# Cross-attention block: lag of two chunks, q formed from x, and new program orders

### What is the reference?

```python
def reference(x, ctx, ...):
    # cross-attention, one head of width 256
    q = layernorm(x) @ Wq + bq
    k, v = ctx @ Wk + bk, ctx @ Wv + bv
    x = x + softmax(q @ k.T * 256 ** -0.5) @ v
    # self-attention: 4 groups of 64 rows, 16 heads of 16, causal, RMS norm of q and k
    x = x + self_attention(layernorm(x), w_qkv, ln_w) @ w_proj
    # 8 experts, each for a fixed share of the rows, 256 -> 1024 -> 256
    xa = layernorm(z, ln_g, ln_b) @ attn_w + attn_b + z      # z = layernorm(x)
    y = gelu(xa[e] @ w1[e] + b1[e]) @ w2[e] + b2[e]
    return x + gelu(y @ next_w + next_b)
```

### What was edited?

The lag goes from three chunks to two. q is formed directly from x: x is multiplied by Wq, and a product with two rows, (-column sums of Wq, bq) by (mean, std), adds the layer norm's mean and the bias; then Wk is folded in. The matrix Wq Wk^T, the centred x and their copies are gone. Chunk 0 has buffers of its own, and its scores and its weighing are plain f32 products of unsplit operands. Loads are issued in a new order, and the programs of TensorE, ScalarE, VectorE and GpSimd are written out step by step in a new order; `scores` is cut in two parts. Weight loads of the experts are waited for by group of four. Below, the diff cut to its core.

```diff
-    LAG = 3
+    LAG = 2
...
+            c0 = sbuf("c0", [P, JB, D + 2], F32, first_chunk)
+            t0 = sbuf("t0", [P, DC, CHUNK], F32, first_chunk)
+            g32 = sbuf("g32", [P, DC, TOK], F32, early)
+            p32 = sbuf("p32", [P, CHUNK], F32, early)
...
             def load_turned(k):
-                if k >= RAW_RING:
+                if k > RAW_RING:
                     sp.wait_ge(tL_ready[k - RAW_RING], 1)
             def load_ctx(k):
-                if k >= RAW_RING:
-                    sp.wait_ge(cL_ready, k - RAW_RING + 1)
+                if k > RAW_RING:
+                    sp.wait_ge(cL_ready[k - RAW_RING], 1)
...
-            sp.dma_start(xT[:].rearrange("p c i -> p (c i)"), x_turned).then_inc(ld_xT, 16)
-            sp.dma_start(x_sb[:].rearrange("p t d -> p (t d)"), x_rows).then_inc(ld_x, 16)
-            for k in range(RAW_RING):
-                load_turned(k)
-                load_ctx(k)
-            load_turned(3)
-            load_ctx(3)
...
-            load_turned(4)
-            load_ctx(4)
-            load_w1(0)
-            for k in range(5, NC):
-                load_turned(k)
-                load_ctx(k)
-                load_w1(k - 4)
+            load_x_rows()
+            load_x_turned()
+            load_bq()
+            load_turned(0)
+            load_turned(1)
+            load_ctx(0)
+            load_vectors()
+            load_turned(2)
+            load_ctx(1)
+            load_turned(3)
+            load_ctx(2)
+            load_ctx(3)
+            load_turned(4)
+            load_weight(wv_sb, 0, D, ld_wv)
+            load_weight(wproj_sb, 1, D, ld_wproj)
+            load_ctx(4)
+            load_turned(5)
+            load_weight(wqkv_sb, 2, 3 * D, ld_wqkv)
+            load_weight(attnw_sb, 5, D, ld_attnw)
+            load_bv()
+            load_ctx(5)
+            load_turned(6)
+            load_ctx(6)
+            load_w1(0)
+            load_w1(1)
+            load_turned(7)
...
-            warm(bank[5], 8)
+            warm(bank[5], 12)
+            def project_x(e):
+                for c in range(DC):
+                    mm(qx_bank[e][:, 0:TOK], wq_sb[:, c, e * P:(e + 1) * P], xT[:, c], start=(c == 0), stop=False)
+            def minus_sums():
+                for c in range(DC):
+                    last = mm(sums_bank[0:1, 0:D], minus_col[:], wq_sb[:, c], start=(c == 0), stop=(c == DC - 1))
+            def turn_stats():
+                for t in range(TT):
+                    last = mm(tok_bank[0:2, t * P:(t + 1) * P], mean_std[:, t], ident[:], start=True, stop=True)
+            def centre_q(e):
+                mm(qx_bank[e][:, 0:TOK], row_pair[0:2, e * P:(e + 1) * P], tok_pair[0:2, :], start=False,
+                   stop=True).then_inc(qx_done, 1)
+            def fold_k(d):
+                for e in range(DC):
+                    pe.wait_ge(qx_ready[e], 1)
+                    last = mm(g_bank[d][:, 0:TOK], wkT[:, e, d * P:(d + 1) * P], qx[:, e], start=(e == 0),
                               stop=(e == DC - 1))
...
+            def scores_high(n):
+                if k == 0:
+                    pe.wait_ge(ld_turned[0], 16)
+                    for c in range(DC):
+                        pe.wait_ge(g32_ready[c], 1)
+                        last = mm(S_bank[n % 2], g32[:, c, own_rows], t0[:, c], start=(c == 0), stop=(c == DC - 1))
+                    last.then_inc(s_done, 1)
+                    return
...
             def weigh(n, part):
+                if k == 0:
+                    pe.wait_ge(ld_ctx[0], 16)
+                    for b in ((0, 1, 2), (), (3,))[part]:
+                        last = mm(A_bank[n % 2][:, 0:D + 2], p32[:, b * P:(b + 1) * P], c0[:, b], start=(b == 0),
+                                  stop=(b == JB - 1))
...
-            scores(0)
-            bias_scores()
-            scores(1)
-            turn_p(0)
-            for n in range(AHEAD):
-                scores(n + 2)
-                if n == 3:
-                    attn_bias()
-                turn_p(n + 1)
-                for part in range(3):
-                    weigh(n, part)
+            minus_sums()
+            project_x(0)
+            project_x(1)
+            turn_stats()
+            centre_q(0)
+            centre_q(1)
+            fold_k(0)
+            fold_k(1)
+            bias_scores()
+            scores_high(0)
+            scores_high(1)
+            scores_low(1)
+            turn_p(0)
+            scores_high(2)
+            scores_low(2)
+            weigh(0, 0)
+            weigh(0, 2)
+            turn_p(1)
+            scores_high(3)
+            scores_high(4)
+            scores_low(4)
+            turn_p(2)
+            weigh(1, 0)
+            weigh(1, 1)
+            weigh(1, 2)
...
 (VectorE)
-                if n == 6:
-                    centre(wv_sb, 0, wv_centred)
-                if n == 8:
-                    centre(wproj_sb, DC, wproj_centred)
+            top(0)
+            top(1)
+            row_means(wv_sb, 0, ld_wv)
+            top(2)
+            centre(wv_sb, wv_centred)
+            low_p(1)
+            gather(0)
+            top(3)
+            top(4)
+            low_rows(4)
+            low_p(2)
...
+            gather(8)
+            row_means(wproj_sb, DC, ld_wproj)
+            low_p(9)
+            top(12)
+            centre(wproj_sb, wproj_centred)
+            low_p(10)
```

More of the change, by code:

```diff
@@ L14, with perceiver_block @@
 QUAD = 32
-def perceiver_block(nc, x_rows, x_turned, ctx_rows, ctx_turned, wq_turned, wk_turned, vectors, weights, xbv,
-                    next_b, w1, b1, w2, b2, out):
+def perceiver_block(nc, x_rows, x_turned, ctx_rows, ctx_turned, wq_rows, wk_turned, vectors, weights, xbq,
+                    xbv, next_b, w1, b1, w2, b2, out):
     D = xbv.shape[0]
@@ L30, in perceiver_block @@
     NS = len(STEPS)
+    FADES = [sum(1 for k, _ in STEPS[:n + 1] if k) for n in range(NS)]
     STEP_OF = {step: n for n, step in enumerate(STEPS)}
-    AHEAD = STEP_OF[NC - 1, 0] + 1
     XSCALE = float(D) ** -0.5
@@ L86, in perceiver_block @@
         parity = sbuf("parity", [P, 2])
-        vec_sb = sbuf("vec_sb", [P, 5, DC])
-        bq_sb, lnw_sb, lng_sb, lnb_sb, attnb_sb = (vec_sb[:, n] for n in range(5))
+        vec_sb = sbuf("vec_sb", [P, 4, DC])
+        lnw_sb, lng_sb, lnb_sb, attnb_sb = (vec_sb[:, n] for n in range(4))
         lnw_par = sbuf("lnw_par", [P, DC, 2])
@@ L203, in perceiver_block @@
+        ld_wv, ld_wproj, ld_wqkv, ld_attnw, ld_nextw = (
+            sem(n) for n in ("ld_wv", "ld_wproj", "ld_wqkv", "ld_attnw", "ld_nextw"))
         ld_ctx = [sem(f"ld_ctx{k}") for k in range(NC)]
         ld_turned = [sem(f"ld_turned{k}") for k in range(NC)]
[L205 to L214, removed]
+        ld_w1 = [sem(f"ld_w1_{g}") for g in range(EGN)]
@@ new lines, in perceiver_block @@
+        ld_w2 = [sem(f"ld_w2_{g}") for g in range(EGN)]
+        consts, dve_order = sem("consts"), sem("dve_order")
+        warm_ready, xres_ready, masks_ready, lnw_ready = (
+            sem(n) for n in ("warm_ready", "xres_ready", "masks_ready", "lnw_ready"))
+        var_ready, rstd_ready, std_ready, sums_done, sums_ready, tok_done, tok_ready = (
+            sem(n) for n in ("var_ready", "rstd_ready", "std_ready", "sums_done", "sums_ready", "tok_done",
+                             "tok_ready"))
@@ L215, in perceiver_block @@
+        qx_done, g_done, qbk_done, qbk_ready = (sem(n) for n in ("qx_done", "g_done", "qbk_done", "qbk_ready"))
+        qx_ready = [sem(f"qx_ready{e}") for e in range(DC)]
+        g32_ready = [sem(f"g32_ready{d}") for d in range(DC)]
         attn_bias_done, attnw_scaled, wv_centred, wproj_centred = (
@@ L304, in _, with load_x_rows, load_x_turned @@
-            for k in range(5, NC):
-                load_turned(k)
-                load_ctx(k)
-                load_w1(k - 4)
[L308 to L312, removed]
+            def load_x_rows():
+                sp.dma_start(x_sb[:].rearrange("p t d -> p (t d)"), x_rows).then_inc(ld_x, 16)
+            def load_x_turned():
+                sp.dma_start(xT[:].rearrange("p c i -> p (c i)"), x_turned).then_inc(ld_xT, 16)
@@ L313, in _, with load_next_b, load_w1_over_raw, load_b1 @@
+            def load_next_b():
+                sp.dma_start(nextb_sb[:], row(next_b)).then_inc(ld_nextb, 16)
+            def load_w1_over_raw():
+                sp.wait_ge(tL_ready[NC - RAW_RING], 1)
+                sp.wait_ge(pv_done, STEP_OF[0, TT - 1] + 1)
+                load_w1(W1_EARLY)
+            def load_b1(g):
+                for k in range(NC - RAW_RING, NC):
+                    sp.wait_ge(tL_ready[k], 1)
                 sp.dma_start(b1_sb[:, g], b1[g * EG:(g + 1) * EG, :].unsqueeze(1).to_broadcast([EG, QUAD, DFF])
@@ L314, in _, with load_last_w2, load_b2, store @@
                              ).then_inc(ld_b1, 16)
+            def load_last_w2():
+                sp.wait_ge(pv_done, NS)
+                load_w2(E - 1)
```

(262 more changed lines are left out.)

416 lines of the change are left out of this document (207 added, 209 removed).

### What does the profiler show before the change?

One profiled execution on the slowest core, in us unless ns is written; L12 is line 12 of the kernel. 1 busy time (PEld: TensorE's weight loads), 2 busy tenths in 40 slices (PEclk: granted clock), 3 DMA queues, 4 the chain that ended last, 5 costly groups with the idle time before them and its releaser, 6 DMA issues.

```text
span 126.7 us, 2395 instructions
## 1 busy us (share of the span) xinstructions
PE 114.9 (91%) x896; PEld 84.1 (66%) x896; DVE 79.5 (63%) x204; ACT 56.2 (44%) x107; POOL 40.4 (32%) x39
## 2 busy tenths in 40 slices
PE   6979978994999999399989999999989999999990
PEld 2545655884999889298989899678657544435460
DVE  1267168936999999989777646695596634040241
ACT  3146728619668493455664353515518111103011
POOL 6028980707677978060700103013002020000000
PEclk9999999999999999999999999999999999999999
DMA  3999558999999893462899999999822000000002
GB/s 111 362 390 418 211 171 280 404 421 404 420 415 388 307 426 147 105 264 79 204 238 220 301 419 420 414 418 407 351 110 98 27 5 0 0 0 5 0 0 83
DMA packets 8300, 29.90 MB, mean 236 GB/s; under 512 B 865, under 2 KB 2018, under 8 KB 7266
## 3 DMA queue, kind: packets, MB, share of 16 engines
q1 hardware_dynamic: 7858, 29.23, 62.6%
q10 hardware_dynamic: 432, 0.53, 1.2%
HBM read 29.50 MB, written 0.26 MB: 235 GB/s over the span
## 4 chain that ended last, share of the span: by engine, by line
PE 50%; DVE 13%; DMA 13%; ACT 8%; issue 6%; SPq 4%; POOL 4%; ACTq 0%
DMA raw_turned<-in_ctx_turned 13%; PE psum L407 9%; PE psum L501 8%; PE psum L682 6%; PE psum L660 6%; PE psum L537 3%; DVE chunk_max L1014 2%; DVE pL L1024 2%; PE psum L594 2%; POOL t_hl L366 2%; PE psum L469 2%; PE psum L466 2%; PE psum L472 2%; ACT p_sb L842 2%; POOL c_hl L361 2%
## 5 line engine op out<-in xcount | busy, mean ns | idle before, releaser
L361 POOL TENSOR_TENSOR c_hl<-raw_ctx,c_hl 128x1024 fp32r<-128x1024 f32 x8 | 17.7, 2216 | 15.1 <-ACT c_hl L820 15.1
L501 PE MATMUL psum<-c_hl,pH 128*128 128x258 f32 (+1 forms) x128 | 19.4, 293 | 0.0
L842 ACT ACTIVATE p_sb<-psum,shift,score_scale 128x512 f32<-128x512 f32 x16 | 12.4, 778 | 13.5 <-DVE shift L1019 10.8
L501 PEld LDWEIGHTS psum<-c_hl,pH 128*128 128x128 f32 x128 | 16.5, 189 | 0.1
L392 POOL TENSOR_TENSOR root<-base,neg_half 128x1 f32<-128x1 f32 (+1 forms) x8 | 4.7, 584 | 34.6 <-DVE base L1091 13.9
L407 PE MATMUL psum<-ident,p_sb 128*128 128x128 f32 x64 | 10.0, 278 | 5.2 <-ACT p_sb L842 3.1
L1024 DVE TENSOR_TENSOR pL<-psum,pH 128x512 fp32r<-128x512 f32 x16 | 11.0, 686 | 4.7 <-ACT pH L852 4.7
L366 POOL TENSOR_TENSOR t_hl<-raw_turned,t_hl 128x1024 fp32r<-128x1024 f32 x5 | 11.9, 2384 | 5.8 <-ACT t_hl L814 5.6
L407 PEld LDWEIGHTS psum<-ident,p_sb 128*128 128x128 f32 x64 | 7.4, 142 | 8.9 <-ACT p_sb L842 7.2
L814 ACT ACTIVATE t_hl<-raw_turned 128x1024 fp32r<-128x1024 f32 x8 | 8.4, 1054 | 8.6 <-DMA raw_turned<-in_ctx_turned 7.4
L852 ACT ACTIVATE pH<-psum 128x512 fp32r<-128x512 f32 x16 | 9.5, 593 | 5.9 <-PE psum L407 5.9
(11 more groups left out here) (168 smaller groups left out, 215.8 us busy)
## 6 DMA issues: line engine op xcount, KB each, us to landing
over_t<-in_L_ffn_w SPq DMA_DIRECT2D x5, 1024.0 KB, 14.4
over_c<-in_L_ffn_w SPq DMA_DIRECT2D x5, 1024.0 KB, 15.6
raw_turned<-in_ctx_turned SPq DMA_DIRECT2D x8, 512.0 KB, 8.6
raw_ctx<-in_ctx_rows SPq DMA_DIRECT2D x8, 512.0 KB, 7.9
w_early<-in_L_ffn_w SPq DMA_DIRECT2D x4, 1024.0 KB, 10.0
over_raw<-in_L_ffn_w SPq DMA_DIRECT2D x1, 1024.0 KB, 8.8
b_sb<-in_L_ffn_b SPq DMA_DIRECT2D x2, 512.0 KB
over_p<-in_L_ffn_w SPq DMA_DIRECT2D x1, 1024.0 KB, 18.3
```

The costliest lines, as they stand in the source:

```text
L361: nc.gpsimd.tensor_tensor(cL[:, k % C_RING], raw[:, k % RAW_RING], cH[:, k % C_RING, :, 0:D].bitcast(F32), ALU.subtract).then_inc(cL_ready, 1)
L501: last = mm(A_bank[n % 2][:, 0:width], left[:, n % P_RING, b * P:(b + 1) * P], right[:, k % C_RING, b], start=(part == 0 and b == 0), stop ...
L842: A(p_sb[:, n % P_RING], S_bank[n % 2], ACT.Exp, bias=shift[:, t, k % SHIFTS:k % SHIFTS + 1], scale=score_scale[:, t:t + 1]).then_inc(p_re ...
```

### What were the times without the change?

| | |
|---|---|
| median of 3 runs | 130.69 us (129.2 to 131.28) |
| profiled execution: time, span | 128.44 us, 126.7 us |
| TensorE matmul (PE) busy | 114.9 us, 91% of the span |
| weight loads (PEld) | 84.1 us, 66% |
| VectorE (DVE) | 79.5 us, 63% |
| ScalarE (ACT) | 56.2 us, 44% |
| GpSimd (POOL) | 40.4 us, 32% |
| DMA | 29.90 MB, mean 236 GB/s |
| granted TensorE clock | 0.9 or more of full speed in all 40 slices |

### What did the forecast say?

TensorE, busy 114.9 of 126.7 us, was taken as the bound, so only its holes could be won. The terms -3.5 - 1.3 + 1.2 + 0.6 = -3.0 us gave 127.6 us, range 124.0 to 130.6.

### Did it help?

Change in run time: -5.4%.

The changed kernel takes 123.08 us (median of 4 runs, 122.26 to 123.36), the kernel before 130.99 us (4 runs, 129.2 to 132.16). The ratio is 0.9461, 95% interval 0.9341 to 0.9581. The profiled execution took 122.26 us with a span of 120.4 us, against 128.44 and 126.7 us.

What follows compares the result with a forecast made beforehand.

Steps and rivals of the forecast that it cites:

- the main mechanism: Cross-attention: TensorE's holes close as chunk 4 loads ahead of 2 MB of weights and VectorE's centring is moved and split.
- the sum: Whole kernel: waits -3.5, start -1.3, f32 chunk 0 +1.2, lag +0.6, together -3.0 us.
- the start: Before the first turned p: q from x skips the weights' product and chunk 0's splitting, estimated to win 1.3 us.
- that hole: TensorE's 2.0 us hole near 51 us, after VectorE's centring of weights; most of it should go.
- Waits recovered: Cross-attention: of 5.2 us of TensorE waits for the exponential and low half of p, 3.5 us won.
- f32 products on chunk 0: Cross-attention: scores 1.72 instead of 1.39 us, weighing 1.73 instead of 1.44 us, adding 1.2 us over two tiles.
- the two terms: Cross-attention: 3.5 us of waits won, against 1.2 us added by f32 products on chunk 0.
- the last term: Lag of two: tile 0 ends one step later, less of tile 1 covers its serial chain, costing some 0.6 us.

### Why was the prediction wrong?

The forecast was faster, 127.6 us with a range of 124.0 to 130.6; measured were 123.08 us, below the range. The direction and the main mechanism were right; the sum was too small. Between the two profiled runs the span fell by 6.3 us, where the sum said 3.0 us. Of the 3.3 us that are missing, 2.3 lie behind the cross-attention and 1.3 in it, and the start gave 0.35 us less than forecast.

- **The main cause**, forecast as such: holes of TensorE in the cross-attention, from a chunk loaded behind 2 MB of weights and from preparations of weights on VectorE. In the kernel before, with that chunk loaded ahead of the weights, those preparations moved, and GpSimd's clearing of a tile moved to its idle start, all work kept, the time fell to 124.3 us beside 130.98 us, ratio 0.9618 (0.954 to 0.9696). The cross-attention ended 4.18 us earlier; the whole change makes it end 4.59 us earlier. With the load alone the ratio was 0.9964 (0.9828 to 1.01), since a hole of 2.93 us opened behind the next preparation. The preparations without the load edit gave 131.55 us beside 131.73 us, but there they still met GpSimd, so that half was not tried cleanly.
- **Why VectorE's preparations make holes** was not seen in the forecast, which only said that most of that hole should go. Two subtractions on 128x256 took 2.82 us beside a GpSimd instruction and 0.62 us without one; two scalings took 4.60, 2.82, 2.75 and at last 0.61 us. The next maximum and so the next exponential stand behind them in VectorE's order. The Trainium skill, page "SBUF — State Buffer", section "Who interferes with whom", says that VectorE and GpSimd share a pair of ports as an exclusive lock, and that the one that issues later "fully blocks" for the whole instruction of the other. It says this, among others, of VectorE's instructions in a two-port mode, which copies, casts and tensor_scalar, the operation here, can enter. The traces agree with the block, 2.82 against 0.62 us; no row shows the mode. The change also takes work off GpSimd (40.4 to 29.2 us busy), which has only two instructions between 30 and 60 us. One meeting of a preparation with GpSimd is left in the changed kernel, at 21.36 us: the same two subtractions took 3.39 us, but the maximum that the next exponential needs stands ahead of them in the new order, and TensorE stood still for 0.71 us in all.
- **Waits recovered**, put at 3.5 of 5.2 us, with 1.2 us given back for f32 products on chunk 0: the stretch from the first turned p to the last weighing went from 59.60 to 55.96 us, -3.64 us instead of the -2.3 us of the two terms. TensorE's recorded idle time in it fell from 4.59 to 0.71 us, so nearly all went, not two thirds. The f32 products cost what was priced where one can see it: weighing a chunk took 1.31 + 0.43 = 1.74 us, forecast 1.73 us. The kernel before with the load, the preparations and the clearing moved, which has no f32 chunk, needed 55.53 us for this stretch, 0.43 us less than the changed kernel.
- **The start**, put at -1.3 us, gave -0.95 us in these two traces, and less in others: in two more traces, of the changed kernel with edits behind that place only, the first turned p began at 18.73 and 18.85 us, against 17.98 us in the changed kernel and 18.93 us before. The difference between the three is the warm-up, which stands first in the chain of waits. Its 12 products took 4.17, 4.92 and 5.04 us in the three traces, the 8 of the kernel before 3.38 us. The diff shows 8 becoming 12, and the sum had no term for it.
- **The step that failed most** is the last term, +0.6 us for the lag, because tile 0 ends a step later and less of tile 1 covers its chain, as if nothing behind the cross-attention could gain. Measured there is -1.71 us (48.17 to 46.46 us), an error of 2.3 us. The term left out the new orders of the self-attention and experts, which only the full diff shows. With the old orders put back there, this stretch took 48.16 us, and the changed kernel 124.73 us, measured in another session. The lag alone, in the kernel before, left the stretch at 48.14 us and made no difference that can be measured: ratio 0.9948 (0.979 to 1.0107). So the order of the late programs is the cause of the 1.7 us, and the forecast cost of the lag does not show.
- **The base.** The sum was read from a profiled run of 128.44 us, quicker than each of the four timed runs beside it, but was taken from the median of 130.69 us. Between the profiled runs the change is 6.18 us, between the medians 7.91 us. The kernel before with the load, the preparations and the clearing moved ran in 124.26 to 124.58 us, the kernel before beside it in 128.71 to 133.74 us. That VectorE and GpSimd meet otherwise from run to run would explain this spread; without traces of those runs it is only argued.

Left open: what the load and the meetings are worth each. In the changed kernel the load, put back, made a hole of 1.20 us and the stretch 0.96 us longer, while its time of 124.14 us lies within the spread. Chunk 0 in f32 and q from x were not tried alone.

### What carries over to other kernels?

Before a hole is put down to an engine's amount of work, compare the duration of the same instruction elsewhere in the trace: here one pair took 0.62 us alone and 2.82 us beside GpSimd, so it was held and not busy. What a hold costs depends on what stands behind it: the changed kernel's hold of 3.39 us left holes of 0.71 us in all, and there the next maximum had been taken first. Removing one hole may move the meeting to the next instruction, as the load alone did here, so two causes in one stage can hide each other until both are removed. And when a diff orders all programs anew, every stage gets a term in the sum, the warm-up and the late ones too, where reading which copy stands ahead of the one that TensorE awaits is enough to find a wait.

### What did the hardware show that was not expected?

The time for which VectorE is held counts as its busy time and not as a wait: it was "busy" for 9.53 of 10 us from 40 to 50 us in the kernel before, and some 2 us of that were the two subtractions being held (2.82 us from 47.94 us on, 0.62 us when free). The list of TensorE's waits in the cross-attention names the exponential or the low half of p, never GpSimd. Even an instruction that clears a tile seems to take part: with chunk 4 loaded earlier, the two scalings of 4.60 us, begun at 35.74 us, were done at 40.34 us, after two GpSimd subtractions and a clearing that ran from 39.19 to 40.19 us; the second subtraction had ended at 39.24 us.
